# Two mixture-of-experts layers worked in parts of the feed-forward width, gate and value columns of a part in one product

### What is the reference?

```python
def _L0_ffn_ref(hidden_states, router_w, router_b, w1, w2):   # 2048 tokens, DIM 256, FFN 1024, 8 experts
    route = softmax(x @ router_w + router_b); max_prob = max(route); max_ind = argmax(route)
    for e in range(8):
        a, g = split(x @ w1[e], 2, axis=1)                    # 1024 + 1024 columns
        out = where(max_ind == e, (silu(a) * g) @ w2[e], out)
    return out * max_prob

def _L1_ffn_ref(x, Wg, W1, W2, W3):                           # HIDDEN 682, 8 experts, the best 2 of each token
    gating = softmax(where(in_top_2, x @ Wg.T, -inf))
    hidden = silu(x @ W1.T) * (x @ W2.T)                      # of each expert
    return sum over experts of (hidden @ W3.T) * gating

x = x + tanh(g_xattn[0]) * retention(layernorm(x), ctx)
x = x + tanh(g_ffn[0]) * _L0_ffn_ref(layernorm(x), ...)
x = x + tanh(g_xattn[1]) * attention(ctx, layernorm(x), ...)
x = x + tanh(g_ffn[1]) * _L1_ffn_ref(layernorm(x), ...)
```

### Which lines change?

`experts` is replaced by two functions. `experts_by_quarters` works a slot of the first layer in four units of 256 columns, `experts_by_thirds` one of the second layer in three of 228. The weights are laid out on the host so that the silu and value columns of a part lie side by side: one product of 512 (456) columns fills one bank with both, in 6 matmuls. Every unit of a slot has rounded weights and a bank of its own, so weights are split a whole slot ahead. TensorE's order becomes: product of unit n + 1, (turn of the next x), down product of unit n - 1, turn of unit n. The middle of the down product of a second-layer part is 114 rows deep, two times, and its result alternates between two banks.

```diff
-    def experts(self, layer, slots, half_w):
+    def experts_by_quarters(self, slots):
+        U = 4
+        HW = F0 // U
+            W = [sb(f"W{i}", [P, UP]) for i in range(2 * U)]
+            Ws = [sb(f"Ws{i}", [P, 2, KC, 2 * HW], F32R) for i in range(U)]
...
                 @block.tensor
+                    def up(n, u, s, par):
+                        pe.wait_ge(w_low, n + 1)
+                        if not first(n, U):
+                            pe.wait_ge(act_ready, n - 3)
+                        if u == 0:
+                            pe.wait_ge(x_low, s + 1)
+                        parts = [(i, j, k) for i, j in ((0, 0), (0, 1), (1, 0)) for k in range(KC)]
                         for m, (i, j, k) in enumerate(parts):
+                            mm = pe.matmul(ps[:, u, 0:2 * HW], xT[par][:, i, k, :], Ws[u][:, j, k, :],
+                                           start=m == 0, stop=m == len(parts) - 1)
+                        mm.then_inc(up_done, 1)
...
-                    def unit(n, j, s):
-                        product_G(n, j)
+                    def unit(n, u, s, par):
+                        side = u % 2
                         if exists(n + 1):
-                            product_A(n + 1, (j + 1) % 4, s + 1 if j % 2 else s)
-                        if j % 2 == 0 and exists(n + 2):
-                            turn_x(s + 1, (j // 2 + 1) % 2)
+                            up(n + 1, (u + 1) % U, s + (u == U - 1), par ^ (u == U - 1))
+                        if u == 0 and exists(n + U):
+                            turn_x(s + 1, 1 - par)
                         if not first(n, 1):
-                            product_D(n - 1, (j + 3) % 4, s if j % 2 else s - 1)
-                        turn_a(n, j)
+                            product_D(n - 1, (u - 1) % U, s - (u == 0), 1 - side)
+                        turn_a(n, side)
...
                 @block.scalar
+                    def unit(n, u, s, par):
+                        side = u % 2
+                        if isinstance(n, int) and n == units - 1:
                             split_high()
                         if not first(n, 1):
+                            copy_a(n - 1, 1 - side)
+                        if exists(n + U):
+                            act.wait_ge(up_done, n + 1)
+                            high(u, s + 1, 1 - par)
+                            if u == 0:
+                                high_x(s + 1, 1 - par)
                         if exists(n + 1):
+                            silu(n + 1, (u + 1) % U, 1 - side)
...
                 @block.vector
+                    def unit(n, u, s, par):
+                        gate(n, u, u % 2)
+                        if u == 0 and not first(s, 1):
+                            weighted_y(s - 1, 1 - par)
+                        if exists(n + U):
+                            low(n + U, u, 1 - par)
+                            if u == 0:
+                                low_x(s + 1, 1 - par)
+
+                    for u in range(U):
+                        low(u, u, 0)
+                        if u == 0:
                             low_x(0, 0)
...
+    def experts_by_thirds(self, slots):
+        U = 3
+        HW = F1_PAD // U
+        CW = HW // 2
...
+                    def product_D(n, u, s, par, side):
+                        ex = expert_of(pe, s)
+                        pe.wait_ge(a_ready, n + 1)
+                        if u == 0 and not first(s, 2):
+                            pe.wait_ge(y_read, s - 1)
+                        for c in range(2):
+                            mm = pe.matmul(ps[:, BY + par, 0:D], aT[side][0:CW, c, :], down(ex, u, c),
+                                           start=u == 0 and c == 0, stop=u == U - 1 and c == 1)
+                        mm.then_inc(D_done, 1)
...
+                    def unit(n, u, s, par):
+                        gate(n, u, (par * U + u) % 2)
+                        if exists(n + U):
+                            low(n + U, u, expert_of(e, s + 1))
+                            if u == 0:
+                                low_x(s + 1, 1 - par)
+                        if u == 1 and not first(s, 1):
+                            weighted_y(s - 1, 1 - par)
```

More of the change, by code:

```diff
@@ L56 @@
 SLOTS1 = 2 * T + E - 1
-def chunks(width):
-    return [(c, min(P, width - c)) for c in range(0, width, P)]
 WIDTHS = {"ident": P, "tri": P, "causal": P, "ones": P, "iota": P, "rev": T * E, "slot": 64, "token": T, "pad": 64}
@@ L422, in route @@
             sb = lambda name, shape, dt=F32: ctx.enter_context(nc.sbuf_tensor(pre + name, shape, dt))
-            spare = self.W_all[:, 2 * EARLY:, :].rearrange("p e c -> p (e c)") if layer == 1 else None
+            spare = self.W_all[:, 3 * EARLY:, :].rearrange("p e c -> p (e c)") if layer == 1 else None
             used = [0]
@@ L651, in _ @@
                     link(e.tensor_copy(self.scatter_idx[:, 0:slots], made_of[:]))
-    def experts(self, layer, slots, half_w):
+    def experts_by_quarters(self, slots):
         nc, ins, ps = self.nc, self.ins, self.ps
[L666 to L672, removed]
-        with ExitStack() as ctx:
[L674 to L681, removed]
-            xT = [sb(f"xT{i}", [P, 2, KC, P], F32R) for i in range(2)]
[L683 to L698, removed]
@@ new lines, in experts_by_quarters @@
+        U = 4
+        HW = F0 // U
+        UP, units = KC * 2 * HW, U * slots
+        W_dram = ins["We0"]
+        with ExitStack() as ctx:
+            sb = lambda name, shape, dt=F32: ctx.enter_context(nc.sbuf_tensor("q_" + name, shape, dt))
+            W = [sb(f"W{i}", [P, UP]) for i in range(2 * U)]
+            Ws = [sb(f"Ws{i}", [P, 2, KC, 2 * HW], F32R) for i in range(U)]
+            xT = [sb(f"xT{i}", [P, 2, KC, P], F32R) for i in range(2)]
+            aT = [sb(f"aT{i}", [P, 2, P]) for i in range(2)]
+            xin = [sb(f"xin{i}", [P, D]) for i in range(2)]
+            act_ = [sb(f"act{i}", [P, HW]) for i in range(2)]
+            y = [sb(f"y{i}", [P, D]) for i in range(2)]
+            from_tok = [sb(f"from{i}", [P, 1], I32) for i in range(2)]
+            to_row = [sb(f"to{i}", [P, 1], I32) for i in range(2)]
+            x_in, y_out = ([self.sem(f"q_{n}{i}") for i in range(2)] for n in ("x_in", "y_out"))
+            w_in = [self.sem(f"q_w_in{i}") for i in range(2 * U)]
+            (from_ready, to_ready, x_turned, x_high, x_low, w_high, w_low, up_done, D_done, sil_ready,
+             act_ready, a_turned, a_ready, y_read) = (self.sem("q_" + n) for n in (
+                 "from_ready", "to_ready", "x_turned", "x_high", "x_low", "w_high", "w_low", "up_done", "D_done",
+                 "sil_ready", "act_ready", "a_turned", "a_ready", "y_read"))
@@ L699, in experts @@
             BT, BY, BX = 4, 6, 7
             def every(eng, unit):
[L703 to L709, removed]
+                for n in range(2 * U):
+                    unit(n, n % U, n // U, n // U)
+                with eng.Fori(1, (slots - 1) // 2) as i:
+                    for v in range(2 * U):
+                        unit(i * 2 * U + v, v % U, i * 2 + v // U, v // U)
@@ L711, in experts @@
+                for n in range(units - U, units):
+                    unit(n, n % U, n // U, n // U % 2)
             first = lambda n, count: isinstance(n, int) and n < count
-            x_before = lambda s, par: (s - par) * 8
-            y_before = lambda s, par: (s - par) * 8 if NY == 2 else s * 16
             exists = lambda n: not isinstance(n, int) or n < units
[L717 to L733, removed]
+            arrivals = lambda s, par: (s - par) * 8 + 16
@@ L735, in experts, with expert_of @@
+            down = lambda ex, u, c: self.W_down[:, bass.ds(ex * U + u, 1), c * D:(c + 1) * D].rearrange("p a d -> p (a d)")
+            def expert_of(eng, s):
+                return eng.value_load(self.slot_expert[0:1, bass.ds(s, 1)], min_val=0, max_val=E - 1)
             with nc.Block() as block:
@@ L737, in _, with fetch @@
                 def _(sp):
[L738 to L753, removed]
+                    def fetch(n, u, s, par):
+                        ex = expert_of(sp, s)
+                        if not first(n, 2 * U):
+                            sp.wait_ge(w_low, n - 2 * U + 1)
+                        sp.dma_start(W[par * U + u][:], W_dram[bass.ds(ex * U + u, 1), :, 0:UP].rearrange(
+                            "a p c -> p (a c)")).then_inc(w_in[par * U + u], 16)
                     every(sp, fetch)
@@ L759, in _ @@
                 def _(pe):
-                    def exact(out, lhs, rhs, ks, start=True, stop=True):
-                        parts = [(i, j, k) for i, j in ((0, 0), (0, 1), (1, 0)) for k in ks]
-                        for m, (i, j, k) in enumerate(parts):
[L763 to L785, removed]
@@ L788, in product_D @@
+                    def product_D(n, u, s, side):
                         ex = expert_of(pe, s)
                         pe.wait_ge(a_ready, n + 1)
```

(151 more changed lines are left out.)

223 lines of the change are left out of this document (187 added, 36 removed).

### What does the profiler show before the change?

How to read it: one execution, slowest core, us unless ns; L and a number is a source line. 1 busy time by engine, 2 the same in 40 slices (tenths; PEclk the granted TensorE clock), 3 DMA queues, 4 the chain that set the end, 5 groups by cost and what they waited for, 6 DMA issues and landing times. The chain is left out here.

```text
span 1339.4 us, 22139 instructions
## 1 busy us (share of the span) xinstructions
PE 1196.3 (89%) x6698; PEld 1033.5 (77%) x6699; DVE 911.1 (68%) x1568; ACT 755.4 (56%) x1432; POOL 492.2 (37%) x438
## 2 busy tenths in 40 slices
PE   6996599999965799999999999999873999999996
PEld 4565488888854688778877887788773899999995
DVE  5675466666635588758875887588747676767773
ACT  2112366666633588648864886377621666666663
POOL 0000122222233367536743675155401244444442
PEclk9995599999997799999999999999966999999998
DMA  8501576666715143314331432043065622221221
GB/s 297 211 0 64 207 248 235 229 237 239 248 46 149 40 95 95 80 32 95 95 80 32 95 95 64 14 96 81 1 262 202 221 39 33 37 37 33 39 35 24
DMA packets 50701, 149.47 MB, mean 112 GB/s; under 512 B 6641, under 2 KB 26865, under 8 KB 42449
## 3 DMA queue, kind: packets, MB, share of 16 engines
q1 hardware_dynamic: 40416, 132.16, 32.1%
q0 software_dynamic: 9792, 16.52, 6.3%
q10 hardware_dynamic: 432, 0.01, 0.0%
HBM read 97.42 MB, written 14.55 MB: 84 GB/s over the span
## 5 line engine op out<-in xcount | busy, mean ns | idle before, releaser
L1458 POOL TENSOR_TENSOR p_Pr<-p_Pr,p_den 128x1024 f32<-128x1024 f32 x128 | 242.4, 1895 | 260.2 <-DVE p_den L1355 260.1
L763 PE MATMUL ps<-e_Ws,e_xT 128*128 128x342 f32 (+1 forms) x1488 | 309.9, 358 | 3.7 <-DVE e_xT L902 3.7
L763 PEld LDWEIGHTS ps<-e_Ws,e_xT 128*128 128x128 f32 x1488 | 250.7, 192 | 24.8 <-issue 4.4
L1284 ACT CAST p_Ph<-ps 128x512 fp32r<-128x512 f32 x256 | 138.4, 591 | 79.8 <-PE ps L1187 79.4
L1363 DVE TENSOR_TENSOR p_Pl<-ps,p_Ph 128x512 fp32r<-128x512 f32 x256 | 164.2, 682 | 23.8 <-ACT p_Ph L1284 23.5
L1350 DVE TENSOR_REDUCE p_nmax<-ps 128x1 f32<-128x1024 f32 x128 | 154.7, 1208 | 18.2 <-PE ps L1178 18.2
L1178 PE MATMUL ps<-p_K,p_Q 128*128 128x512 f32 x512 | 146.3, 408 | 10.9 <-DMA p_Q<-p_qHL 10.9
L1274 ACT ACTIVATE p_Pr<-ps,p_nmax 128x1024 f32<-128x1024 f32 x128 | 144.3, 1127 | 12.9 <-DVE p_nmax L1350 12.3
L908 DVE TENSOR_TENSOR e_act<-e_act,ps 128x342 f32<-128x342 f32 (+1 forms) x124 | 71.5, 577 | 116.8 <-PE ps L763 111.5
L1187 PE MATMUL ps<-const,p_Pr 128*128 128x128 f32 x1024 | 137.2, 277 | 8.6 <-DVE p_Pl L1363 5.2
L1187 PEld LDWEIGHTS ps<-const,p_Pr 128*128 128x128 f32 x1024 | 117.9, 141 | 33.8 <-POOL p_Pr L1458 12.9
(11 more groups left out here) (194 smaller groups left out, 1896.4 us busy)
## 6 DMA issues: line engine op xcount, KB each, us to landing
e_W<-in_We SPq DMA_DIRECT2D x46, 1024.0 KB, 5.4
W_all<-in_We SPq DMA_DIRECT2D x8, 2136.0 KB, 13.5
p_K<-p_kHL SPq DMA_DIRECT2D x64, 256.0 KB, 4.2
p_Q<-p_qHL SPq DMA_DIRECT2D x64, 256.0 KB, 4.3
W_down<-in_We SPq DMA_DIRECT2D x1, 8192.0 KB, 24.0
normed<-t_XN SPq DMA_DIRECT2D x8, 512.0 KB, 6.3
p_kv<-p_hold SPq DMA_DIRECT2D x6, 512.0 KB, 6.1
X<-in_x SPq DMA_DIRECT2D x1, 2048.0 KB, 12.0
```

The source lines that it names most:

```text
L763: mm = pe.matmul(out, lhs(i, k), rhs(j, k), start=start and m == 0, stop=stop and m == len(parts) - 1)
L1284: act.copy(Ph[(t // 2) % 2][:, 4 * g:4 * g + 4, (t % 2) * P:(t % 2 + 1) * P], ps[:, BTA + g, :].rearrange("p (c q) -> p c q", q=P)).then_i ...
L1458: pool.tensor_tensor(Pr[t % 3][:], Pr[t % 3][:], den[:, t:t + 1].broadcast_to([P, KEYS]), ALU.mult).then_inc(s_norm, 1)
```

### How fast was the old version?

| | |
|---|---|
| median of 3 runs | 1339.55 us (1337.26 to 1339.66) |
| profiled execution, its own time / its span | 1341.43 us / 1339.4 us |
| busy: TensorE, VectorE, ScalarE, GpSimd | 89%, 68%, 56%, 37% |
| first expert layer, 150 to 400 us: TensorE, VectorE, ScalarE busy | 235.46, 157.43, 151.94 us of 250 |
| second expert layer, 1040 to 1340 us: the same | 283.32, 196.55, 187.23 us of 300 |
| granted TensorE clock in these two stretches | 0.97, 0.98 of full speed |
| gate on VectorE (L908), 512 columns / 342 columns | 688 ns / 511 ns |
| `low` on VectorE (L897), 1024 / 684 elements a row | 1221 ns / 868 ns |
| TensorE's recorded waits, 1040 to 1340 us | 2.8 us for the weighted result (2 times), 0.7 us for a copy |

### What was expected?

The prediction took TensorE to bound both expert stretches. Its terms, -3.9 - 2 - 1.7 + 3 + 2.8 = -1.8 us, gave 1337.7 us, range 1331 to 1344.

### Faster or slower?

The kernel now needs 0.71% more time.

The change makes the kernel slower: 1349.42 us against 1340.82 us (medians of nine runs each), ratio 1.0071 with a 95% interval of 1.0056 to 1.0086. The forecast was 1337.7 us.

The account below looks back on a forecast made before the run.

Parts of the forecast that it names:

- the larger loss: First layer, a slot's first unit: the gate comes some 0.15 us late for TensorE's turn, +3 us over 22 slots.
- two gains in the second layer: Second layer: fewer, longer matmuls save 3.9 us over 39 slots, and a second result bank saves 2 us.
- the other loss: First layer's end: splitting the attention weights waits for the last quarter's silu, so GpSimd's 6.95 us start 2.8 us later.
- The start: First layer's start: low_x no longer waits behind a whole unit's splits, about -1.7 us.
- Fewer, longer matmuls in the second layer: Second layer: 18 matmuls of 456 columns replace 24 of 342, 3.84 against 3.94 us a slot, -3.9 us over 39 slots.
- The second result bank: Second layer: it takes away most of the 2.8 us that TensorE waited for the weighted result, -2 us.
- strongest rival: Late gate costs 0.4 us a slot, per-matmul cost not saved: 1346 us; no chance of its own, slower had 0.19.

### Why was the prediction wrong?

The forecast was a sum of five terms that gave 1337.7 us, 1.8 us faster than before; measured was 0.71% slower, 1349.42 against 1340.82 us. The first layer's two losses had been named, and both came; with both taken away by reordering alone the kernel took 1340.17 us, ratio 1.0001 (0.9985 to 1.0016). The forecast failed because the larger loss was sized at half and two gains in the second layer did not exist. Of the 10.4 us between the change forecast (-1.8) and the one measured (+8.6), the absent gains make 5.9, the undersized loss 2.5 and the other loss 0.7; the rest is within what a stage moves from run to run.

**The main cause of the slowdown: a gate held behind a wait in VectorE's order.** A slot is 128 tokens of one expert, now worked in four units in the first layer. In a slot's first unit VectorE was given the weighted result, which needs the last down product of the slot before, ahead of the split of the next weights (`low`), whose inputs were ready, and both ahead of the next gate. It waits up to 2.3 us for that product (44.9 us in 20 waits), then does 0.48 + 1.22 + 0.42 us, and TensorE stands before its turn (the transposes of what the gate makes). A slot takes 10.43 us instead of 10.07. With the weighted result moved behind the splits a slot takes 10.11 us, the stage 256.95 us instead of 262.43, and the kernel 1343.4 us, ratio 1.0024 instead of 1.0071. The split starts 1.69 us after ScalarE's rounding for it had ended (177.96 + 1.05 = 179.01, against 180.70), behind the weighted result that was put ahead of it. The Trainium skill, PSUM — Partial Sum Buffer, section "Engine vs sequencer instructions", states that VectorE's queue is strict first in, first out; the trace agrees with it here.

**Where this term was mis-sized.** The mechanism was right; the price said that the gate comes 0.15 us a slot late, +3 us in all. It was 0.32 us (units of 2.79 us against 2.47) in each of 20 slots, and taking it away gave the stage 5.5 us back. The lateness is the small difference of two long sums, so a small error in either doubles it. One such error can be seen: at the only place of the old trace where VectorE waits for a down product, the weighted result starts 0.20 us after TensorE begins what follows that product (384.50 against 384.30); in the new steady slots it starts 0.39 to 0.42 us after (180.30 against 179.88). That is as much as the price was short, but the prediction does not show its sum, so it is not shown that it erred here.

**The rounding of the attention weights.** Forecast: splitting these weights waits for the last silu, and GpSimd's part of it starts 2.8 us later. Measured: 5.46 instead of 2.66 us behind the weighted result of the last slot but one, just that. Another 0.7 us came on top because the three roundings, 2.93 us in one piece on ScalarE, also delay the last copies for TensorE, which stands 2.60 us and then runs at a granted clock of 0.50, so that the last weighted result comes only when GpSimd has ended. With one rounding in each of the last three units the stage, 262.43 us long, became 3.1 us shorter and the kernel took 1346.26 us.

**The start.** Forecast: -1.7 us, as the remainder of x no longer waits behind a whole unit's splits. Measured: 9.03 to 7.34 us from the first weight load to the first up product. Right.

**Fewer, longer matmuls in the second layer.** Forecast: 17 ns per matmul do not depend on columns, so 18 of 456 columns save 0.1 us a slot against 24 of 342, -3.9 us. Measured: 1.33 us for six, 3.99 against 3.94 us a slot; the slots average 7.26 us before and after. The 17 ns came from a line through two sizes, each measured over a series of 12 that ends in another kind of work. It was applied to series of six, and there the price differs: at 512 columns a matmul takes 0.247 us in a series of six and 0.238 in one of twelve, and at 456 columns 0.222, not 0.213 us. With the second layer alone changed the kernel took 1339.8 us, ratio 1.0003 (0.9985 to 1.0021): the saving is not there.

**The second result bank.** Forecast: -2 us, as TensorE no longer waits for the weighted result to leave its bank. TensorE no longer waits for it, but VectorE still waits for the store of the one buffer behind the bank (8.7 us in 3 waits) and holds the gates back: TensorE's 2.8 us of waits became one of 1.2 us for a gate. With two such buffers the last weighted result came 1.7 us earlier behind its product, yet the kernel took 1350.12 us, the same within the noise, and TensorE waited early in the stage for a gathered slot of x (2.8 us). What places the long units early in the stage in each run was not settled; they are there before and after.

**The other way that was named.** The prediction's strongest rival, a gate late by 0.4 us a slot and no saving per matmul, is nearly what happened. It was put at 1346 us; by the forecast's own terms it adds up to 1347.4 (-2 - 1.7 + 22 x 0.4 + 2.8 = 7.9 us above the 1339.55 us it started from).

The Trainium skill, Perfetto Trace Analysis, section "Optimizing Scalar/DVE Operations", says that where Scalar and Vector are not saturated and yet cause bubbles on other engines, breaking up their instructions may let work complete sooner. No run here bears out that finer parts are enough: VectorE is busy 67% of the time, its gates went from 688 to about 410 ns, and a new bubble came with them from the order. What helped was another order of the same instructions.

### What carries over to other kernels?

When a stage is cut into smaller units, go through each in-order engine and ask what stands behind every wait: put work whose inputs are ready ahead of work that waits for the bottleneck engine's newest result, as the slack behind a wait shrinks with the unit. A term that is a difference of two long chains deserves a range as wide as its errors, and a wait that recurs in each slot is multiplied by the number of slots. Compare stages and not spans, and each over several runs: here a stage with unchanged code differed by 3.9 us between the two profiles and hid nearly half of the 8.6 us that the medians show.

### What did the runs show of the hardware?

The attention, with the same code in each kernel, took 578.70, 574.85, 576.99, 578.86, 577.14, 580.65 and 581.12 us in the seven profiled executions; the granted clock over it was 0.96 in the longest and 0.97 in the shortest. What makes the difference was not found.

A gather of x that is issued beside a load of resident weights can come late. With the weighted result moved behind the splits in the first layer (second layer as in the changed kernel) it went out at 1058.38 us, the 2.1 MB load at 1058.73, and TensorE started on x at 1065.8, 7.4 us after the issue and after a wait of 3.1 us. In the run with two buffers for the weighted result the median from issue to landing of eight gathers was 3.0 us. That the load is what held the gather up was not tried apart. The granted clock then fell, by the stretches of that run (columns: stretch, its us, busy us of TensorE, weight load, VectorE, ScalarE, GpSimd, clock, DMA share, GB/s):

```profile
1050.00:1061.00 11.00, 11.00 (x58) 9.64 (x58) 7.48 (x14) 7.65 (x15) 4.76 (x5) 1.00 0.75 230
1061.00:1066.00 5.00, 1.85 (x10) 1.35 (x9) 2.52 (x3) 1.50 (x3) 3.55 (x3) 0.97 0.99 404
1066.00:1072.00 6.00, 5.91 (x16) 4.57 (x16) 1.66 (x3) 2.32 (x5) 0.42 (x1) 0.50 0.27 67
1072.00:1090.00 18.00, 18.00 (x95) 15.68 (x94) 11.31 (x20) 11.71 (x24) 8.16 (x10) 0.99 0.19 29
```

After those idle microseconds TensorE runs at the lower of its two levels, 1.2 GHz, for some 6 us: the two units there took 7.56 us, the wait included, and 4.09 us instead of 2.55 and 2.33. TensorE waited for a gather at this place in four of the six profiles of the second layer in thirds; the layer took 310.82 to 313.15 us in these and 308.86 and 309.03 us in the other two.
